# Splitting the expert weights on POOL in pieces of 512 columns

## The edit

POOL does each 128x2048 matrix in four pieces of 512 columns: it rounds a piece, waits for that, subtracts the piece, and goes to the next. It was one rounding and one subtraction for a matrix. The counts of the semaphore weights_split grow to match (16 for an expert instead of 4). The same elements are computed, in the same order of engines, and the places of the weight loads and scatters in POOL's order stay.

```diff
+SPLITS = 4 * PIECES          # PIECES = 4, PIECE = KC * D // PIECES = 512
...
-                pool.sem_inc(weights_split, 4)
+                pool.sem_inc(weights_split, SPLITS)
...
                     for m, (hi, lo) in enumerate(flat_parts(s)):
-                        pool.tensor_copy(hi, raw[m][:, :]).then_inc(weights_split, 1)
-                        pool.wait_ge(weights_split, 4 * e + (2 * m + 1))
-                        pool.tensor_tensor(lo, raw[m][:, :], hi.bitcast(F32), ALU.subtract) \
-                            .then_inc(weights_split, 1)
+                        for k in range(PIECES):
+                            cols = slice(k * PIECE, (k + 1) * PIECE)
+                            pool.tensor_copy(hi[:, cols], raw[m][:, cols]).then_inc(weights_split, 1)
+                            pool.wait_ge(weights_split, SPLITS * e + 2 * (m * PIECES + k) + 1)
+                            pool.tensor_tensor(lo[:, cols], raw[m][:, cols], hi[:, cols].bitcast(F32), ALU.subtract) \
+                                .then_inc(weights_split, 1)
...
-                pool.wait_ge(weights_split, 8)
+                pool.wait_ge(weights_split, 2 * SPLITS)
...
-                        pool.wait_ge(weights_split, 4 * e + 4)
+                        pool.wait_ge(weights_split, SPLITS * e + SPLITS)
...
-                        pe.wait_ge(weights_split, 4 * e + 4)
+                        pe.wait_ge(weights_split, SPLITS * e + SPLITS)
```

## The computation

```python
logits = xt @ Wr + br
top_p, top_idx = jax.lax.top_k(softmax(logits), 2)
weights = top_p / top_p.sum(axis=-1, keepdims=True)
xe = xn[None] * ln_g[:, None, :] + ln_b[:, None, :]
h = gelu(einsum('end,edh->enh', xe, W1) + b1)      # D 256 -> H 1024
y = einsum('enh,ehd->end', h, W2) + b2             # H 1024 -> D 256
out = (weights[:, :, None] * sel(y, top_idx)).sum(axis=1)
```

## Baseline

| what | value |
| --- | --- |
| time, median of 3 (lowest to highest) | 2394.5 us (2392.12 to 2401.62) |
| profiled execution: its time, its span | 2392.14 us, 2390.4 us |
| expert stage in the span | from about 1713 us to the end |
| busy over the whole span | PE 88%, DVE 78%, POOL 60%, ACT 58% |
| PE waits in the expert stage for DVE h_lo (L1948) | 12.6 us, 6 times, longest 2.4 |
| PE waits behind the split at 1824 us | 1.98 us for the DMA of xs (L1923), 0.79 us for h_lo (L1948) |
| starts of y (L2047) around that split | 1818.63, 1831.26, 1846.98, 1858.71 us |
| starts of the first scatter of a group, undisturbed | 1797.83, 1809.56, 1821.29 us |
| mean granted clock, 1835.8 to 1847.5 us and 1847.5 to 1859.2 us | 0.87 and 1.00 |

### One profiled run, no edit

The page is one execution under the profiler, slowest core; times in us unless marked ns, Lnnn a source line. Parts: engine busy times, 40 slices in busy tenths (PEclk is TensorE's granted clock), DMA queues, the critical chain, the costliest instruction groups (busy, mean ns, idle before and its releaser), DMA issues. The chain is left out here.

```text
span 2390.4 us, 57771 instructions
## 1 busy us (share of the span) xinstructions
PE 2100.4 (88%) x13709; PEld 1664.7 (70%) x13710; DVE 1857.6 (78%) x5305; ACT 1384.5 (58%) x2593; POOL 1444.9 (60%) x1488
## 2 busy tenths in 40 slices
PE   3785799999999999999999999676199999999998
PEld 1674566666666666666666666575199999999998
DVE  7576799999999999999999999576256656656654
ACT  0344676777767777767777776266244444444443
POOL 0454777777777777777777777256624435434422
PEclk6898899999999999999999999887599999999999
DMA  4554777777777778777887777553333233233222
GB/s 132 106 163 113 212 227 227 228 231 228 227 230 226 233 224 234 222 230 229 229 230 223 234 226 214 175 179 130 138 54 74 43 80 73 39 81 78 38 43 44
DMA packets 282769, 391.30 MB, mean 164 GB/s; under 512 B 74486, under 2 KB 212230, under 8 KB 282592
## 3 DMA queue, kind: packets, MB, share of 16 engines
q0 software_dynamic: 93216, 267.31, 39.9%
q1 hardware_dynamic: 182448, 117.02, 17.8%
q10 hardware_dynamic: 7056, 6.43, 1.0%
HBM read 333.89 MB, written 57.74 MB: 164 GB/s over the span
## 5 line engine op out<-in xcount | busy, mean ns | idle before, releaser
L1046 POOL DMA_INDIRECT kv_in<-kv_table,src_i x864 | 820.5, 950 | 273.3 <-issue 205.8
L1208 DVE TENSOR_TENSOR kv_in<-kv_in,dkv 128x1024 f32<-128x1024 f32 x432 | 525.8, 1217 | 23.0 <-ACT dkv L1087 20.1
L1087 ACT ACTIVATE dkv<-dkv 128x1024 f32<-128x1024 f32 x432 | 435.2, 1007 | 82.6 <-PE dkv L1125 67.1
L1165 PE MATMUL agg_ps<-kv_in,onehot 128*128 128x256 f32 x1728 | 450.1, 383 | 1.1 <-DVE onehot L1226 1.1
L1875 POOL DMA_INDIRECT out_x<-weighed,row_i x106 | 164.5, 1552 | 404.0 <-DVEq L2057 373.8
L1983 ACT ACTIVATE h_ps<-h_ps,b_cols 128x256 f32<-128x256 f32 x424 | 171.3, 446 | 302.6 <-PE h_ps L1935 302.5
L1236 DVE CUSTOM_DVE_ANT_0 kv_in<-kv_in,q_ps 128x256 f32<-128x256 f32 x864 | 326.3, 414 | 24.9 <-PE q_ps L1150 21.5
L1165 PEld LDWEIGHTS agg_ps<-kv_in,onehot 128*128 128x128 f32 x1728 | 295.0, 189 | 34.9 <-issue 1.9
L1226 DVE TENSOR_SCALAR onehot<-iota_free,meta_in,factor 128x128 f32<-128x128 f32 x864 | 270.3, 371 | 16.5
L1149 PEld LDWEIGHTS q_ps<-q_hi,onehot_t 128*128 128x128 f32 x864 | 162.1, 188 | 161.4 <-issue 161.4
L1149 PE MATMUL q_ps<-q_hi,onehot_t 128*128 x864 | 268.7, 333 | 3.1 <-issue 2.9
(11 more groups left out here) (315 smaller groups left out, 4601.8 us busy)
## 6 DMA issues: line engine op xcount, KB each, us to landing
rel_in<-rel_rows SPq DMA_DIRECT2D x216, 128.0 KB
ea_in<-in_edge_attr_t SPq DMA_DIRECT2D x864, 32.0 KB
xs<-slot_x SPq DMA_DIRECT2D x55, 272.0 KB
kv_in<-kv_table,src_i POOLq DMA_INDIRECT x864, 3.5
kv_table<-kv_out SPq DMA_DIRECT2D x49, 256.0 KB
w_raw<-in_w POOLq DMA_DIRECT2D x12, 1024.0 KB
agg<-in_x SPq DMA_DIRECT2D x7, 896.0 KB, 10.8
res_table<-agg ACTq DMA_DIRECT2D x49, 128.0 KB
```

Of the source, the lines that this page charges most:

```text
L1046: pool.indirect_dma_start(kv_in[:, u, :], None, kv_table, bass.IndirectOffsetOnAxis(ap=src_i[:, h, u:u + 1], axis=0)) \
L1087: act.activation(dkv[:, p % 3, :, :], dkv[:, p % 3, :, :], ACT.Silu).then_inc(dkv_silu[p % 3], 1)
L1165: mm = pe.matmul(agg_ps[:, ds(slot, D)], onehot[:, p % 3, k, :], kv_in[:, 2 * p + k, D:2 * D], start=False, stop=(p == PAIRS - 1 and k == 1))
L1208: dve.tensor_tensor(kv, kv, dkv[:, p % 3, :, :], ALU.mult).then_inc(kv_made[p % 3], 1)
```

## Timing with the edit

Slower: a run takes 0.53% more time than it did.

| kernel | median (lowest to highest) | ratio to the kernel before, 95% interval |
| --- | --- | --- |
| before | 2393.77 us (2392.12 to 2401.62, 6 runs) | |
| changed | 2407.97 us (2403.61 to 2410.56, 6 runs) | 1.0053 [1.0036, 1.0070] |

The change makes the kernel 14.2 us slower, 0.5%. The profiled executions show most of it: spans of 2390.4 and 2401.9 us.

The account below looks back on a forecast made before the run. TensorE was taken to bound the kernel, save some 34 us lost behind six splits. Five splits cost plus 5 us, the last wins about 4, the first 1 to 2: near zero, so 2394 us, range 2382 to 2402.

Parts of the forecast that it names:

- Small VectorE operations stand still until the POOL operation in hand ends, and pieces shorten that: Behind each split: tag copy (3.71 us) and two products (4.91) held by POOL subtractions; copy would lose at most 1.27 us.
- TensorE's wait of 1.98 us for the slots goes: Behind a split: with the tag copy held less, the next slots load some 2.4 us earlier, so this wait should go.
- The won waits turn into the wait for the scatter: At the splits: VectorE waits for the scatter queued behind POOL's split, so gains and losses sum to near zero.
- The pieces make the split 1.6 us longer: POOL's split: 15.0 us in pieces against 13.4 whole, so VectorE's release comes 1.6 us later, near 1849.6.
- The release comes 5.35 us after the second scatter begins: Behind the split: the scatter's DMA releases VectorE 5.35 us after the second scatter begins, as at 1847.99 before.
- the forecast 6.9: Each of five splits with a weight load loses about 6.9 us against a mean of 5.8: plus 5 us.
- The last split, with no weight load behind it, wins 4 us: The last split has no weight load behind it and was to win about 4 us.
- The first split wins 1 to 2 us: The first split, ahead of group 0, was to win about 1 to 2 us.
- If the scatter lands sooner, most of the 34 us comes back: Rival: scatter lands sooner than 5.35 us, VectorE is freed, about 2368 us; faster by over 0.5% had chance 0.17.

## Review

### Why the prediction was wrong

The main cause: each split on POOL took 16.1 us in pieces instead of 13.6, and the scatter that has to land before VectorE makes the next rows stands behind the split in POOL's queue. VectorE waited 33.3 us for it at the five splits with a weight load behind them (0.8 us before the change). Its step behind that wait (live) began 32.4 to 32.8 us after the last start of y before the split, and 29.4 to 30.5 us after it before the change: 12.8 us later in all, and TensorE lost 13.1 us more. With the last piece of each split left out and the piece size kept, the kernel took 2393.5 us; in pieces, but with one scatter moved between the two matrices, 2364.7 us; in pieces, with the weight load cut to a sixteenth, 2393.3 us.

What TensorE lost at those five splits, by what it waited for (us):

| kernel | h_lo behind the two products that POOL holds up | slots (xs) | h_lo behind the landing of the scatter | lost without a wait | sum |
| --- | --- | --- | --- | --- | --- |
| before | 10.2 | 8.9 | 0 | 9.9 | 29.0 |
| pieces (the change) | 6.3 | 10.4 | 12.6 | 12.8 | 42.1 |
| pieces, the last one left out | 6.0 | 12.3 | 2.3 | 8.6 | 29.2 |
| pieces, small weight load | 6.2 | 0 | 13.6 | 10.9 | 30.7 |
| pieces, one scatter between the matrices | 1.4 | 0 | 0 | 3.0 | 4.4 |

The waits hide one another, as TensorE stands for one thing at a time: with the small weight load those for the slots are gone, and those behind the landing are a little longer. A column is not what its cause alone would save.

Part of what is lost without a wait is TensorE at the lower clock: the granted clock was 0.50, the 1.2 GHz level, from 1855.0 to 1858.0 us, behind the wait of 3.94 us that ended at 1853.78.

That length alone makes the kernel slower was seen with whole matrices too: with 1024 columns subtracted twice it took 2410.5 us. There it cost by another way, as VectorE's products were held for 6.97 us and VectorE waited only 1.9 us for the scatter.

- "Small VectorE operations stand still until the POOL operation in hand ends, and pieces shorten that": right. The tag copy went from 3.71 to 1.04 us, the two products from 4.91 to 2.02 us. The Trainium skill, "SBUF — State Buffer", section "SBUF: two separate sides", says that VectorE and GpSimd share a pair of ports; when the VectorE operation is in a 2-port mode, or has two inputs in SBUF and POOL's operation reads SBUF, the one that starts first holds the pair for its whole instruction and the other fully blocks. The trace agrees: before the change the tag copy, begun at 1827.63 us, ended within 0.03 us of the subtraction on POOL.
- "TensorE's wait of 1.98 us for the slots goes", with no other wait for the slots in the sum: this step failed. The wait went at that place, but one came back a group later. There TensorE waited 1.76 us, as the load of the slots now began together with the weight load (tag copy done at 1839.2, weight load started at 1839.3). In total 10.2 us of such waits became 10.4, and at two of the five splits this was the last wait of TensorE (3.0 and 3.2 us). With the weight load cut to a sixteenth they were gone, which shows what they came from.
- "The won waits turn into the wait for the scatter": right in its mechanism. The 33.3 us show it, and so does the kernel with the last piece left out, whose split is 1.9 us shorter: TensorE's waits behind the landing fell from 12.6 to 2.3 us.
- The step that failed most is the size of the wait for the scatter. "The pieces make the split 1.6 us longer" came out at 2.5 us. The mean durations were taken from pieces that POOL had done earlier (1271 and 607 ns); in the expert stage they were 1287 and 681 ns, and about 0.08 us passes between each rounding and its subtraction, eight times instead of two.
- "The release comes 5.35 us after the second scatter begins" came out at 5.4 to 6.3 us. At the split at 1822.87 us the release came 32.8 us after the y before the split, and 29.4 us before the change: 3.4 us later, not 1.6. Over the five splits that step of VectorE began 1.9 to 3.4 us later, 2.6 in the mean; at three of them it had not waited for the scatter at all before. So each of the five splits lost 8.4 us on average instead of the forecast 6.9, 13.1 us more in all than before instead of 5.
- "The last split, with no weight load behind it, wins 4 us": wrong, it won 0.4 us. The release was no longer needed there, but five of VectorE's short steps each met a piece in turn. VectorE's timeline of the changed kernel at this split:

```profile
2259.43 0.90 DVE L2054 SCALAR_TENSOR_TENSOR live<-gate_of,row_of 128x2 f32<-128x2 f32 x1
2260.36 0.52 DVE L2056 TENSOR_TENSOR row_i<-live,dump 128x2 int32<-128x2 f32 x1
2260.91 2.09 DVE L2059 TENSOR_SCALAR weighed<-y,gate_of 128x256 f32<-128x256 f32 x2
2263.25 1.00 DVE L2007 COPY gate_of<-raw_tags 128x2 f32 x1 [0.24 <-DVE weighed L2059]
2264.28 0.51 DVE L2008 TENSOR_TENSOR row_of<-raw_tags,dump 128x2 f32<-128x2 f32 x1
```

  Undisturbed these take 0.15, 0.16, 0.74, 0.17 and 0.16 us, so 3.6 us were lost in them. TensorE waited 1.96 us for h_lo, and then the granted clock fell. The windows of that stretch (us, busy times of each engine, then the granted clock):

```profile
2266.00:2269.00 3.00, 2.34 (x15) 2.34 (x16) 3.00 (x6) 1.08 (x2) 2.11 (x4) 0.81 0.00 0
2269.00:2274.00 5.00, 5.00 (x36) 5.00 (x35) 0.99 (x3) 0.00 (x0) 2.98 (x2) 0.77 0.58 98
```

  Matmuls began 0.21 us apart, at the 1.2 GHz level (granted clock 0.51 from 2267.8 to 2271.2 us), for 3.4 us and 0.12 us apart before and after. That makes about 1.5 us of the 4.4 lost; 0.6 us more was lost ahead of it, in the first group of the split. The forecast missed 3.6 us by this split and 8.1 us by the five others, together 11.7 us, and the spans differ by 11.5 us where about nothing was forecast.
- "The first split wins 1 to 2 us": right. TensorE's wait for x_lo ahead of the first group fell from 4.67 to 2.76 us; 0.8 us of it was lost again in the groups behind.
- "If the scatter lands sooner, most of the 34 us comes back" did not hold. With the small weight load it landed 3.7 to 3.9 us after it began, and 6.1 us were still lost at each of the five splits. TensorE's waits behind the landing were 13.6 us even so, as the scatter still stood behind the whole split. The kernel that got the time back issued one scatter sooner, in an order in which the waits for the slots went too.

Not settled: how the 2.3 us a split that the weight load costs divide between the scatter's later landing and the slots' later landing; and how much of the 43 us won by moving a scatter between the matrices is the scatter's. In that order the weight load also starts 6.0 us after the tag copy instead of 0.1, so that the slots' load has the time it takes alone (3.7 us), and no kernel has one without the other. Nor do pieces win by themselves, or the order: whole matrices with the scatter moved took 2407.2 us, as TensorE's waits for the slots grew from 10.2 to 28.4 us.

### What to carry to other kernels

When an operation is cut up to free another engine, ask what stands behind it in its own queue: here the pieces shortened VectorE's tag copy by 2.7 us and its two products by 2.9 us, and the 2.5 us that they added to the split went into a wait that was already binding by 0.3 us at that split. Count such a wait as a price per us of added length before the gain is counted (13 us in all here). Then try to move the queued work (here one scatter between the two matrices): in that order the same pieces were worth 43 us against whole matrices, and the kernel was 31 us faster than the one before (2364.7 against 2395.5 us, run beside it).

### What the runs showed of the hardware

- A chain of short VectorE operations does not meet one piece but several: five steps of 0.15 to 0.74 us took 5.0 us beside pieces of 0.6 and 1.3 us. Small pieces bound each wait, not their sum.
- The first rounding behind a scatter took 0.6 us longer than the others, in pieces and whole: 1.21 instead of 0.61 us in pieces, 2.49 instead of 1.89 us whole. Its cause was not looked for.
- VectorE was released 5.4 to 6.3 us after the second scatter began while 2 MB of weights were being loaded, and 3.7 to 3.9 us after it with 128 KB. TensorE had the slots 7.1 to 7.2 us after the tag copy when the weight load started within 0.3 us of it, and 3.7 to 3.8 us after it when none ran beside them.
- At two places of the changed kernel the granted clock fell only once TensorE was busy again after a wait: the waits of 3.94 and 1.96 us ended at 1853.78 and 2266.66 us, and matmuls came at the 1.2 GHz level from 1855.0 and 2267.8 us on, for 3 to 3.4 us. The granted clock was 1.00 over the stretch with the first wait (1847.5 to 1853.7 us) and 0.71 over the busy one behind it (1853.7 to 1859.5 us).
